# An autoencoder by Strassen-like products on one core: the eight form preparations of each run one per step instead of spread over twelve

## The chip, the cores and the metric

The kernel runs on one core of one Trainium2 chip. The metric is the device time of one execution in microseconds (us), here a median of three runs. Five engines work at once, each through its own list of instructions in program order, and wait for one another only by semaphores: TensorE (PE in the rows), VectorE (DVE), ScalarE (ACT), GpSimd (POOL) and SyncE (SP), which here issues every DMA.

## The reference

x is 512 rows by 2 layers by 1024, and both weights are float32. The biases are small random vectors.

```python
B, L, D, F = (1024, 2, 1024, 4096)
f = jax.nn.relu(jnp.einsum('bld,ldf->bf', x, W_enc) + b_enc)
x_hat = jnp.einsum('bf,lfd->bld', f, W_dec) + b_dec
```

The B of these lines is that of the setup; the x that is passed has 512 rows. So there are two matrix products: 512 x 2048 by 2048 x 4096 with bias and ReLU, and 512 x 4096 by 4096 x 2048 with bias.

## The kernel before

Every product of float32 matrices is made of three products of rounded parts (high by high, low by high, high by low: lines 502 to 504), and each two-by-two block product is made with seven block products instead of eight. To this end both sides are first added and subtracted blockwise.

**Steps.** The work is a row of 16 chunks of 8 steps, 128 steps in all, numbered here 0 to 127 (`s` in the code). The chunks belong to six runs: enc1 (four chunks, steps 0 to 31), enc2 (four, 32 to 63), dec1 (two, 64 to 79), dec2 (two, 80 to 95), dec3 (two, 96 to 111), dec4 (two, 112 to 127). A step takes one slice of 128 along the contraction. In enc1, dec2 and dec3 it holds four block products (24 matmuls of 128x512), called a step of four here; in enc2, dec1 and dec4 three (18 matmuls), a step of three.

**What a step needs of VectorE and ScalarE.** The weights of a step are loaded by SyncE into one of four raw buffers (`w_raw`). VectorE adds the blocks of the next step (`w_sums(s + 1)`: three instructions in a step of four, one in a step of three), ScalarE rounds the weights to their high part (`hi(s, 0)`, `hi(s, 1)`), and VectorE subtracts to get the low part (`lo(s, 0)`, `lo(s, 1)`). Both parts lie in `w_split`, which has two step buffers: `hi` of step s waits until TensorE is done with step s - 2. So VectorE can be at most about one step ahead of TensorE.

**Forms.** The other side of the products, x or the activations, is prepared once for each run and pair of slices: `forms[:, i]` for i = 0 to 7. A form costs VectorE four instructions: two sums (`form_sums`, into `s_sum`) and two subtractions (`form_lo_direct`, `form_lo_sums`); and ScalarE two roundings (`form_his`). Step k of the first chunk of run r reads form (r, k), and all later chunks of the run read it again. Form (r, i) overwrites form (r - 1, i), which is read for the last time in step k = i of the last chunk of run r - 1. `form_step(r, i)` (line 72) gives the step in which each engine's list has it, and `FORMS_AT` turns that round. For run 0 it is i - 1.

**Take-outs.** After a chunk its sums are taken out of PSUM and combined in SBUF (`place`): by `copy_out` on ScalarE and by `take_out` on VectorE. They stand in VectorE's list in step k = 1 of the next chunk (after enc1 three in k = 1; after enc2 and dec4 four in k = 1; after dec2 and dec3 three in k = 1, two in k = 2, two in k = 3; after dec1 none). TensorE waits in step k = 0 of the next chunk for single ones of these before it overwrites their banks.

**VectorE's order within a step s** (lines 437 to 464): the four take-outs or the first one; the sums of a form; `w_sums(s + 1)`; `lo(s, 0)`; further take-outs of k = 1; `lo(s, 1)`; the subtractions of a form; the remaining take-outs. ScalarE's (lines 293 to 307): `hi(s, 0)`, `hi(s, 1)` with the copies between or behind them, then the two roundings of a form, then the transposed tiles with bias and activation. In the chunks that follow an enc2 or a dec4 chunk, TensorE also transposes eight groups of four 128x128 blocks.

**The second load of x.** The block of pair 7 is overwritten within enc1 and is loaded again for run 1, into the place that pair 4 leaves. SyncE issues that load (line 212) behind the weights of step `again = form_step(1, 4) + RAW` (line 207) and only once form (1, 4) is done; the weights of later steps are queued behind it.

Of the kernel before, what the change touches and what calls it, by code (L numbers as in the profile page):

```python
# [6 lines left out]
def autoencoder_kernel(nc, xT, w_enc, b_enc, w_dec, b_dec, outT):  # L7
# [34 lines left out]
    RUN_LAST = [PAIRS * max(n for n, ch in enumerate(CHUNKS) if ch[0] == r) for r in range(len(RUNS))]  # L42
# [27 lines left out]
             if n and (CHUNKS[n - 1][1] == "enc2" or CHUNKS[n - 1][1] == "dec4")]  # L70

    def form_step(r, i):
        return i - 1 if r == 0 else RUN_LAST[r - 1] + 2 + (11 * i + 3) // 7

    FORMS_AT = {}
    for r in range(len(RUNS)):
        for i in range(PAIRS):
            FORMS_AT.setdefault(form_step(r, i), []).append((r, i))
# [5 lines left out]
    with ExitStack() as ctx:  # L84
# [82 lines left out]
        def _(sp):  # L167
# [36 lines left out]
            for s in range(RAW, PAIRS):  # L204
                load_x(s, X_PLACE[s], x_loaded[s])
                load_w(s)
            again = form_step(1, 4) + RAW
            for s in range(PAIRS, STEPS):
                load_w(s)
# [356 lines left out]
```

## Time and profile before

| | |
|---|---|
| time, median of 3 runs | 693.06 us (692.59 to 694.87) |
| time of the profiled execution | 693.06 us |
| its span in the profile | 691.3 us |
| TensorE busy | 649.4 us (94%) |
| VectorE busy | 599.0 us (87%) |
| ScalarE busy | 339.2 us (49%) |
| chain that ended last | TensorE 68%, VectorE 25%, issue 4% |
| DMA | 126.90 MB, mean 184 GB/s |

The profile gives the busy time of each engine, who waited for whom, and each instruction with start and duration. An instruction of VectorE is shown until its result is written, and the next one starts before that; the distance from start to start is what one costs the engine. A matmul is shown with 0.39 us, but the next one starts sooner too. A row of the timeline joins neighbouring instructions of one form: "x2" behind it, with the time from the first start to the last end.

### The profile page before, as it was taken

What the parts mean: (1) busy time and instruction counts of PE and PEld (TensorE: products, weight loads), DVE (VectorE), ACT (ScalarE), POOL (GpSimd) and SP (SyncE); (2) the same over time, 40 slices, a digit from 0 to 9 for tenths busy, and PEclk for the clock granted to TensorE, in tenths of its full rate; (3) what the DMA queues carried; (4) which work ended last, traced back from release to release, by engine and by line L of the source; (5) the groups of instructions that cost most, each with busy time, mean ns of one, the idle gap of its engine ahead of it and who ended that gap; (6) DMA issues with size and microseconds to landing.
All of it is one profiled execution on the core that took longest, in us unless ns stands there. A gap on an engine that the chain in (4) does not pass through costs nothing.

```text
span 691.3 us, 7987 instructions
## 1 busy us (share of the span) xinstructions
PE 649.4 (94%) x2888; PEld 527.4 (76%) x2888; DVE 599.0 (87%) x773; ACT 339.2 (49%) x423; POOL 0.7 (0%) x6
## 2 busy tenths in 40 slices
PE   2989999999999999999999999998979998989996
PEld 0867888888878888888888888876757876767885
DVE  4999989879999858579994999999999999999844
ACT  3455335354564444556566665454444453454452
POOL 0000000000000000000000000000000000000000
PEclk9999999999999999999999999999999999999999
DMA  8966675665566564647455665654545554445524
GB/s 300 306 186 187 199 223 182 203 191 165 157 199 204 179 197 138 197 137 224 141 191 175 185 211 185 206 189 136 183 146 159 183 182 140 159 143 181 191 101 181
DMA packets 66518, 126.90 MB, mean 184 GB/s; under 512 B 4784, under 2 KB 4784, under 8 KB 66480
## 3 DMA queue, kind: packets, MB, share of 16 engines
q1 hardware_dynamic: 66480, 126.40, 56.9%
q8 instruction: 23, 0.38, 0.2%
q14 instruction: 15, 0.12, 0.1%
HBM read 122.18 MB, written 4.19 MB: 183 GB/s over the span
## 4 chain that ended last, share of the span: by engine, by line
PE 68%; DVE 25%; issue 4%; DMA 1%; ACT 1%; SPq 0%; DVEq 0%; ACTq 0%
PE sums L502 22%; PE sums L504 22%; PE sums L503 22%; DVE w_split L321 9%; DVE w_raw L321 5%; DVE place L321 5%; DVE forms L321 3%; PE sums L514 3%; DVE s_sum L321 3%; DMA w_raw<-w_enc 1%; ACT place L270 0%; ACT place L282 0%; ACT forms L250 0%; ACT w_split L232 0%; ACT forms L248 0%
## 5 line engine op out<-in xcount | busy, mean ns | idle before, releaser
L502 PE MATMUL sums<-w_split,forms 128*128 128x512 f32 x896 | 357.4, 399 | 34.8 <-DVE w_split L321 26.9
L232 ACT CAST w_split<-w_raw 128x1024 fp32r<-128x1024 f32 (+1 forms) x256 | 240.2, 945 | 297.1 <-PE sums L504 219.2
L504 PE MATMUL sums<-w_split,forms 128*128 128x512 f32 x896 | 352.0, 393 | 0.0
L503 PE MATMUL sums<-w_split,forms 128*128 128x512 f32 x896 | 351.8, 393 | 0.0
L321 DVE TENSOR_TENSOR w_split<-w_raw,w_split 128x1024 fp32r<-128x1024 f32 (+1 forms) x256 | 268.8, 1086 | 61.1 <-ACT w_split L232 61.0
L502 PEld LDWEIGHTS sums<-w_split,forms 128*128 128x128 f32 x896 | 169.8, 189 | 81.1 <-issue 29.6
L504 PEld LDWEIGHTS sums<-w_split,forms 128*128 128x128 f32 x896 | 169.8, 190 | 36.1
L503 PEld LDWEIGHTS sums<-w_split,forms 128*128 128x128 f32 x896 | 170.1, 190 | 33.5
L321 DVE TENSOR_TENSOR w_raw<-w_raw 128x512 f32<-128x512 f32 x256 | 176.2, 688 | 9.2 <-DMA w_raw<-w_enc 4.8
L321 DVE TENSOR_TENSOR place<-place,sums 128x1024 f32<-128x1024 f32 x28 | 32.5, 1214 | 8.1 <-PE sums L504 8.1
L321 DVE TENSOR_TENSOR place<-place 128x1024 f32<-128x1024 f32 x28 | 33.1, 1218 | 0.0
L321 DVE TENSOR_TENSOR forms<-s_sum,forms 128x512 fp32r<-128x512 f32 x48 | 32.8, 684 | 0.2
L321 DVE TENSOR_TENSOR s_sum<-place 128x256 f32<-128x256 f32 (+1 forms) x48 | 26.6, 554 | 5.1 <-DMA place<-xT 3.0
L270 ACT COPY place<-sums 128x1024 f32<-128x1024 f32 x26 | 26.4, 1017 | 8.5 <-PE sums L504 8.5
L321 DVE TENSOR_TENSOR forms<-place,forms 128x512 fp32r<-128x512 f32 (+1 forms) x48 | 26.5, 551 | 1.4 <-ACT forms L248 1.4
L514 PE MATMUL sums<-ident,place 128*128 128x128 f32 x192 | 26.0, 273 | 0.9 <-DVE place L321 0.9
L514 PEld LDWEIGHTS sums<-ident,place 128*128 128x128 f32 x192 | 22.7, 140 | 5.2 <-DVE place L321 1.3
L250 ACT CAST forms<-s_sum 128x512 fp32r<-128x512 f32 x24 | 14.9, 620 | 15.8 <-DVE s_sum L321 15.4
L246 ACT CAST forms<-s_sum 128x512 fp32r<-128x512 f32 x24 | 14.9, 620 | 14.1 <-DVE s_sum L321 14.0
L282 ACT ACTIVATE place<-sums,b_enc_sb 128x512 f32<-128x512 f32 x32 | 21.0, 682 | 0.0
L243 ACT CAST forms<-place 128x512 fp32r<-128x512 f32 x24 | 14.8, 616 | 2.2 <-DMA place<-xT 2.2
L321 DVE TENSOR_TENSOR s_sum<-s_sum 128x256 f32<-128x256 f32 x24 | 10.2, 425 | 0.8
(16 smaller groups left out, 47.7 us busy)
## 6 DMA issues: line engine op xcount, KB each, us to landing
w_raw<-w_enc SPq DMA_DIRECT2D x96, 512.0 KB, 5.0
w_raw<-w_dec SPq DMA_DIRECT2D x96, 512.0 KB, 4.5
w_raw<-w_enc SPq DMA_DIRECT2D x32, 256.0 KB, 3.0
w_raw<-w_dec SPq DMA_DIRECT2D x32, 256.0 KB, 2.7
place<-xT SPq DMA_DIRECT2D x9, 512.0 KB, 7.6
outT<-place SPq DMA_DIRECT2D x16, 256.0 KB, 2.2
b_enc_sb<-b_enc SPq DMA_DIRECT2D x1, 16.0 KB, 8.8
b_dec_sb<-b_dec SPq DMA_DIRECT2D x1, 8.0 KB, 9.3
```

The costliest lines, as they stand in the source:

```text
L232: nc.scalar.copy(split(s, q, 0), w_pos(s, 2 * q, n)).then_inc(hi_done, 1)
L243: nc.scalar.copy(forms[:, i, 0, 0:3:2, :], place[:, at:at + kh + 2:kh + 1, :]).then_inc(form_hi, 1)
L246: nc.scalar.copy(forms[:, i, 0, 1:4:2, :], s_sum[:]).then_inc(form_hi, 1)
L250: nc.scalar.copy(forms[:, i, 0, 0:3:2, :], s_sum[:]).then_inc(form_hi, 1)
L270: nc.scalar.copy(whole(dst), banks(p)).then_inc(copied, 1)
L282: nc.scalar.activation(place[:, at:at + 2, :], src, ACT.Relu, bias=b_enc_sb[:, col:col + 1]).then_inc(tile_out, 1)
L321: return nc.vector.tensor_tensor(out, a, b, op)
L502: nc.tensor.matmul(out, v_hi, w_hi, start=k == 0, stop=False)
L503: nc.tensor.matmul(out, v_lo, w_hi, start=False, stop=False)
L504: last = nc.tensor.matmul(out, v_hi, w_lo, start=False, stop=k == PAIRS - 1)
L514: last = nc.tensor.transpose(sums[:, bank, b * P:(b + 1) * P], src, ident[:])
```

## The change

One expression is changed, and with it the step in which VectorE and ScalarE have each form of runs 1 to 5, and the place of the second load of x in SyncE's queue:

```diff
     def form_step(r, i):
-        return i - 1 if r == 0 else RUN_LAST[r - 1] + 2 + (11 * i + 3) // 7
+        return i - 1 if r == 0 else RUN_LAST[r - 1] + i + 2
```

RUN_LAST[r - 1] is the first step of the last chunk of the run before. Counted from the first step of the new run, forms 0 to 7 stood at -6, -4, -3, -1, 0, 2, 3, 5 and now stand at -6, -5, -4, -3, -2, -1, 0, 1. `again` goes from 36 to 34. No instruction is added or removed, and the list of TensorE is the same.

VectorE's list around steps 90 to 92 (k = 2 to 4 of the last chunk of dec2; `s_sum` rows are a form's sums, `forms` rows its subtractions, `w_raw` the weight sums of the next step, `w_split` the low parts, `place` the take-outs), before:

```order
L321 TENSOR_TENSOR forms<-place,forms 128x2x256
L321 TENSOR_TENSOR forms<-s_sum,forms 128x2x256
L321 TENSOR_TENSOR place<-place 128x1024 x2
L321 TENSOR_TENSOR w_raw<-w_raw 128x512 x3
L321 TENSOR_TENSOR w_split<-w_raw,w_split 128x1024 x2
L321 TENSOR_TENSOR place<-place 128x1024 x2
L321 TENSOR_TENSOR s_sum<-place 128x256
L321 TENSOR_TENSOR s_sum<-s_sum,place 128x256
```

The same stretch after:

```order
L321 TENSOR_TENSOR forms<-place,forms 128x2x256
L321 TENSOR_TENSOR forms<-s_sum,forms 128x2x256
L321 TENSOR_TENSOR place<-place 128x1024 x2
L321 TENSOR_TENSOR s_sum<-place 128x256
L321 TENSOR_TENSOR s_sum<-s_sum,place 128x256
L321 TENSOR_TENSOR w_raw<-w_raw 128x512 x3
L321 TENSOR_TENSOR w_split<-w_raw,w_split 128x1024 x2
L321 TENSOR_TENSOR forms<-place,forms 128x2x256
L321 TENSOR_TENSOR forms<-s_sum,forms 128x2x256
L321 TENSOR_TENSOR place<-place 128x1024 x2
L321 TENSOR_TENSOR s_sum<-place 128x256
L321 TENSOR_TENSOR s_sum<-s_sum,place 128x256
```

Step 91, which had only weights and two take-outs, now holds form 1 of dec3 as well, and so does every step from 90 to 97.

VectorE's list from the end of step 64 to step 65 (k = 0 and 1 of the first chunk of dec1; the four `place` rows take out the last chunk of enc2), before:

```order
L321 TENSOR_TENSOR forms<-place,forms 128x256
L321 TENSOR_TENSOR forms<-s_sum,forms 128x2x256
L321 TENSOR_TENSOR place<-place,sums 128x1024 x4
L321 TENSOR_TENSOR w_raw<-w_raw 128x512
L321 TENSOR_TENSOR w_split<-w_raw,w_split 128x1024
L321 TENSOR_TENSOR w_split<-w_raw,w_split 128x512
```

After:

```order
L321 TENSOR_TENSOR forms<-place,forms 128x256
L321 TENSOR_TENSOR forms<-s_sum,forms 128x2x256
L321 TENSOR_TENSOR place<-place,sums 128x1024 x4
L321 TENSOR_TENSOR s_sum<-place 128x512
L321 TENSOR_TENSOR s_sum<-s_sum 128x256
L321 TENSOR_TENSOR w_raw<-w_raw 128x512
L321 TENSOR_TENSOR w_split<-w_raw,w_split 128x1024
L321 TENSOR_TENSOR w_split<-w_raw,w_split 128x512
```

The sums of form 7 now stand between the take-outs and the weights of step 65, where no form stood.

## Rows read from the trace of the kernel before

**Rows 1.** Groups with shapes apart: busy and mean ns, idle before, releasers.

```profile
L502 PE MATMUL sums<-w_split,forms 128*128 128x512 f32 x896 | 357.4, 399 | 34.8 <-DVE w_split L321 26.9 <-DVE place L321 7.0 <-ACT w_split L232 0.6
```

**Rows 2.** Timeline of VectorE, step 34 to 35: start, us, instruction, [idle before].

```profile
207.59 0.42 DVE L321 TENSOR_TENSOR forms<-place,forms 128x256 fp32r<-128x256 f32 x1
...
208.72 0.69 DVE L321 TENSOR_TENSOR s_sum<-place 128x512 f32<-128x512 f32 x1
...
209.79 0.69 DVE L321 TENSOR_TENSOR w_raw<-w_raw 128x512 f32<-128x512 f32 x1
210.39 1.82 DVE L321 TENSOR_TENSOR w_split<-w_raw,w_split 128x1024 fp32r<-128x1024 f32 x2
212.13 0.42 DVE L321 TENSOR_TENSOR forms<-place,forms 128x256 fp32r<-128x256 f32 x1
```

**Rows 3.** Timeline of VectorE, step 90.

```profile
462.68 0.42 DVE L321 TENSOR_TENSOR s_sum<-place 128x256 f32<-128x256 f32 x1
...
463.48 2.14 DVE L321 TENSOR_TENSOR w_raw<-w_raw 128x512 f32<-128x512 f32 x3
465.53 2.35 DVE L321 TENSOR_TENSOR w_split<-w_raw,w_split 128x1024 fp32r<-128x1024 f32 x2
467.80 0.69 DVE L321 TENSOR_TENSOR forms<-place,forms 128x512 fp32r<-128x512 f32 x1
...
469.00 2.35 DVE L321 TENSOR_TENSOR place<-place 128x1024 f32<-128x1024 f32 x2
```

**Rows 4.** Timeline of TensorE: first matmuls of steps 25, 26 and 35.

```profile
160.36 0.39 PE L502 MATMUL sums<-w_split,forms 128*128 128x512 f32 x1
...
165.79 0.39 PE L502 MATMUL sums<-w_split,forms 128*128 128x512 f32 x1
...
211.75 0.47 PE L502 MATMUL sums<-w_split,forms 128*128 128x512 f32 x1 [0.21 <-DVE w_split L321]
```

**Rows 5.** Timeline of VectorE: `lo(26, 0)` and `lo(26, 1)`.

```profile
163.24 2.35 DVE L321 TENSOR_TENSOR w_split<-w_raw,w_split 128x1024 fp32r<-128x1024 f32 x2
```

**Rows 6.** DMA issues of the page: KB each, median us to landing.

```profile
place<-xT SPq DMA_DIRECT2D x9, 512.0 KB, 7.6
```

**Rows 7.** Timeline of VectorE: low parts of step 58; take-outs at step 65.

```profile
311.51 1.82 DVE L321 TENSOR_TENSOR w_split<-w_raw,w_split 128x1024 fp32r<-128x1024 f32 x2
...
339.67 4.61 DVE L321 TENSOR_TENSOR place<-place,sums 128x1024 f32<-128x1024 f32 x4
```

**Rows 8.** Timeline of TensorE: first matmuls of steps 58 and 65.

```profile
314.12 0.48 PE L502 MATMUL sums<-w_split,forms 128*128 128x512 f32 x1
...
346.36 0.39 PE L502 MATMUL sums<-w_split,forms 128*128 128x512 f32 x1
```

**Rows 9.** Timeline of VectorE: low parts of step 74.

```profile
384.15 1.82 DVE L321 TENSOR_TENSOR w_split<-w_raw,w_split 128x1024 fp32r<-128x1024 f32 x2
```

**Rows 10.** Timeline of TensorE: first matmuls of steps 74 and 85.

```profile
387.27 0.39 PE L502 MATMUL sums<-w_split,forms 128*128 128x512 f32 x1
...
439.69 0.39 PE L502 MATMUL sums<-w_split,forms 128*128 128x512 f32 x1
```

**Rows 11.** Timeline of TensorE: first of step 90, fourth product of 96, step 100.

```profile
468.62 0.39 PE L502 MATMUL sums<-w_split,forms 128*128 128x512 f32 x1
...
514.61 0.50 PE L502 MATMUL sums<-w_split,forms 128*128 128x512 f32 x1 [3.74 <-DVE place L321]
...
536.22 0.47 PE L502 MATMUL sums<-w_split,forms 128*128 128x512 f32 x1 [2.01 <-DVE w_split L321]
```

**Rows 12.** Stretches: length, busy by engine, then granted clock, DMA share, GB/s.

```profile
515.00:518.40 3.40, 3.40 (x10) 2.62 (x9) 3.30 (x6) 1.08 (x2) 0.00 (x0) 0.50 0.44 120
```

**Rows 13.** Timeline of VectorE: low parts of step 106.

```profile
567.87 2.35 DVE L321 TENSOR_TENSOR w_split<-w_raw,w_split 128x1024 fp32r<-128x1024 f32 x2
```

**Rows 14.** Timeline of TensorE: first matmuls of steps 106 and 117.

```profile
570.71 0.39 PE L502 MATMUL sums<-w_split,forms 128*128 128x512 f32 x1
...
632.66 0.39 PE L502 MATMUL sums<-w_split,forms 128*128 128x512 f32 x1
```

## The prediction, as it was put on record before the changed kernel ran

> **What bounds the kernel now.** I read the groups first. TensorE's only idle time of size stands before L502, the first matmul of a product [rows 1]: 34.8 us, of which it waits 26.9 for the low parts of the weights (`w_split` on VectorE) and 7.0 for take-outs. The forms, which the change moves, are no releaser there at all: they are ready long before they are read. So the kernel is bound by TensorE for most of its length, and by VectorE's list wherever that falls behind. What a form costs is therefore not its own lateness but the lateness of the weights that stand behind it in VectorE's list. The rest is read from two timelines, VectorE's and TensorE's, around the five places where one run follows another.
>
> **Costs, start to start.** TensorE: a step of four is 165.79 - 160.36 = 5.44 us [rows 4], 24 matmuls of 0.227; a step of three, with 18, is 4.08. VectorE [rows 3]: a form's sums 463.48 - 462.68 = 0.80, three weight sums 465.53 - 463.48 = 2.05, two low parts of 1024 2.27 (1.13 each), a form's subtractions 469.00 - 467.80 = 1.20, a take-out 1.13 (four end after 4.61, the last write included [rows 7]). For the runs of three products [rows 2]: sums 1.07, one weight sum 0.60, low parts 1.74 (1.13 + 0.60), subtractions 0.94 where nothing of the next form follows at once. Where the sums of the next form stand right behind them, 0.19 is added (207.59 to 208.72 is 1.13 where 0.94 is work). So a form is 2.00, and 2.20 in every step of a row of forms.
>
> A step of four without a form costs VectorE 4.32 against TensorE's 5.44: 1.12 to spare. With a form it costs 6.51: 1.07 too much. A step of three costs 2.34 and has 1.74 to spare; with a form 212.13 - 207.59 = 4.54 [rows 2], 0.46 too much. The change puts a form into every one of eight steps in a row, where before two steps of five rested.
>
> **The lead.** I call lead the time from the end of `lo(s, 0)` to TensorE's start of step s. It cannot fall below about 0.15: 211.75 less (210.39 + 1.22), the duration 1.22 being 2.35 less 1.13 [rows 2, 4, 5]. A lead that would fall below is a stall of TensorE. From step to step it changes by TensorE's step less VectorE's interval between the two `lo`.
>
> **Run 1 (steps 26 to 34).** Lead at 26: 165.79 - 164.46 = 1.33 [rows 4, 5]. Step 27: 1.33 + 5.44 - 6.51 = 0.26. Step 28 would be -0.81: a stall of 0.96. Steps 29 and 30: 1.07 each. At 31 VectorE sums the first weights of three (interval 5.06): 0.53; at 32, 0.91; at 33 (4.08 against 4.54), 0.45. Between `lo(33, 0)` and `lo(34, 0)` stand three take-outs, the half low part, the subtractions of form 7, a weight sum and a low part: 3.40 + 0.60 + 0.94 + 0.60 + 1.13 = 6.67, so 0.45 + 4.08 - 6.67 = -2.14: a stall of 2.29. Together 5.4. Before, steps 26 to 35 took 45.96 [rows 4] where nine free steps (six of four, three of three) are 44.88: 1.1 of stall, all behind the late forms. **Net +4.3.**
>
> **Run 2 (58 to 65).** Here TensorE also transposes, which leaves VectorE time: 58 to 64 take 28.04, that is 346.36 - 314.12 [rows 8] less the 4.2 that step 64 takes at least. Six steps with a form cost VectorE 27.24. The lead at 58 is 314.12 - 312.73 = 1.39 [rows 7, 8], so it is 2.2 at 64 and there is no stall yet. But then come half a low part 0.60, subtractions 0.94, four take-outs 4.54, the sums of form 7 1.07, 0.60 and 1.13: 8.88 up to `lo(65, 0)`. TensorE starts step 65 at -2.2 + 8.88 + 0.15 = 6.8 after step 64, where it took 4.2. **Net +2.6.** Behind it only weights follow.
>
> **Run 3 (74 to 82).** Lead at 74: 387.27 - 385.37 = 1.90 [rows 9, 10]. Four steps of 0.46: 1.44, 0.98, 0.52, 0.06 (a stall of 0.09 at 78). Steps 79 and 80 have three weight sums ahead of a step of three (interval 5.98): 1.90 each. Step 81: 1.07; 82: 0.07. Together 5.0. Before, 74 to 85 took 52.42 [rows 10] where six steps of three and five of four are 51.68: 0.7. **Net +4.3.**
>
> **Run 4 (90 to 100).** Lead at 90: 1.87 [rows 3, 11]. Intervals to 91 and 92, each with a form and two take-outs: 1.13 + 1.20 + 2.27 + 0.80 + 2.05 + 1.13 = 8.58, stalls of 1.42 and 3.14. Then 1.07 at each of 93 to 96. Step 96 starts at 468.62 + 32.64 + 8.84 = 510.1. Its fourth product waits for the third take-out: from the end of `lo(96, 0)` 1.13 + 1.20 + 1.13 + 0.80 + 2.05 + 1.13 + 2.27 = 9.71, so at 519.8 instead of 514.61 [rows 11], 5.2 later. What follows hides part: before, TensorE was ready for step 100 at 536.2 - 2.2 and waited for two more late forms. Those are gone now (VectorE would have `lo(100, 0)` at 538.4), and TensorE's own way from the fourth product, 19.4 long with a stretch of half clock in it, ends at 539.2. **Net +2.9**, or +2.2 where VectorE's time decides.
>
> **Run 5 (106 to 116).** Lead at 106: 1.62 [rows 13, 14]. 107: interval 8.59, stall 1.68; 108: 3.15; 109 and 110: 1.07 each; 111 and 112 none (interval 5.06); 113: interval 0.60 + 0.94 + 1.13 + 1.07 + 0.60 + 1.13 = 5.47, stall 0.63; 114 (two take-outs, the last subtractions): 1.46; 115 and 116 (two take-outs each, 4.60): 0.52 each. Together 10.1. Before, 106 to 117 took 61.95 where six of four and five of three are 53.04: 8.9. **Net +1.2.** The same four forms and seven take-outs are paid either way; only the rest in the steps of three is lost.
>
> **The sum.** 4.3 + 2.6 + 4.3 + 2.9 + 1.2 = 15.3 us. Runs later than 117 and run 0 keep their lists. The profiled execution has 693.06 us, 1.8 over its span and equal to the median of the runs; the sum is put on top of that: **708.4 us**.
>
> **What costs nothing.** ScalarE has the same forms in the same steps; it is half busy, and its roundings wait for VectorE's sums, which are late with the rest. A form's overwrite waits for TensorE's step s - 2, for which `hi(s, 1)` has waited just before, so no wait is new. The second load of x moves two steps up, and its consumer four: form (1, 4) ends at about 192.6 in the new timeline (step 30 at 190.65, less 0.15, plus 1.13 and 0.94), and the sums of form 7 are due at 202.1 (step 32 at 201.5, less 0.9, plus 0.60 and 0.94). That leaves 9.5 us for a transfer with a median of 7.6 [rows 6]. A landing after 11 instead would make VectorE stand for 1.5. The weights of step 35, queued behind it, wait for `lo(31, 1)` anyway, which comes later than form (1, 4).
>
> **Duration or distance.** The distance between starts is shorter than the duration: 2.27 for two low parts whose row says 2.35, and 6.51 for a step whose single durations add up to about 6.7; I took the distances [rows 2, 3]. The Trainium skill, "VectorE: DVE Perf Modes", section "The DRAIN you can't avoid", says that the next VectorE operation does not start until the pipeline of the one before is empty, which taken strictly would price each instruction by its full duration. By it the ten or so additional late steps with a form would each cost 0.2 more and the sum would be about 2 us higher; the trace's starts disagree with the strict reading.
>
> **Rivals.**
> (a) *More half clock.* After the 3.74 us of idle at 514.61 TensorE ran at clock 0.50, its level of 1.2 GHz, from 515.0 to 518.4 [rows 11, 12], which costs up to 1.7. The stalls of 2.29 at step 34, of about 2.6 at 64 to 65 and the two of 1.90 at steps 79 and 80 lie between that and smaller ones, and the sum holds no half clock behind them. Where VectorE stays the bound, as at 92 and 108, the loss is hidden; behind 34, 65 and after a longer stall at 96 it is not. One or two more such stretches give 710 to 713.
> (b) *Part of the lag is covered.* If VectorE finds the 0.19 between forms filled, or if TensorE's old stalls behind copies (as in step 80) go too, each of the five terms falls by 0.5 to 1.5: 701 to 705.5.
> (c) *No effect.* The lead that VectorE has in front of each stretch, at most 5.4 us by the two buffers, might cover the row of forms: 693. Against it: the leads of 1.3 to 1.9 in the rows, since take-outs of the same chunk have just eaten them.
> (d) *Faster.* The forms in steps +2, +3 and +5 of a new run, behind its take-outs, are gone, and with them old stalls: 1.1 in run 1, 0.7 in run 3, about 2.2 at step 100, and in run 5 four of the 8.9. That alone gives 8 us less, 685. It decides if a step of four with a form costs VectorE less than 5.44; the rows say 6.51. The Trainium skill, "Perfetto Trace Analysis", section "Optimization Strategy", advises to make the dependencies of the contended engine start sooner, which the change does for forms; the row of waits names the weights, and these start later.
>
> **How the numbers follow.** Forecast (706 to 710): 0.60. (a): 0.17. (b): 0.15. (c): 0.04. (d): 0.04. The range takes the forecast, most of (a) and the nearer part of (b): 703 to 712. A change within 0.3%, about what a measurement of this kernel can tell from none, is 691.0 to 695.1: 0.04; slower 0.92; faster 0.04.
>
> **What would show it.** TensorE's idle before L502 grows from 34.8 to about 48, all of the growth behind `w_split` and `place` on VectorE. The first matmul of step 35 comes at about 216, 4.3 later than 211.75; step 65 about 7 later than 346.36; step 85 about 11 later than 439.69; step 100 about 14; step 117 about 15. Inside run 4 the fourth product of step 96 waits over 5 us. VectorE's and ScalarE's busy times stay. The prediction is wrong if the idle of VectorE before a crossing turns out to be movable (leads above 3 at steps 28 to 30), or if an added wait of ScalarE or of the second x load appears.

## The result and the profile after

The changed kernel takes 709.46 us (median of four runs, 708.26 to 711.91) against 692.83 before: 1.0241 times the time, 95% interval 1.0221 to 1.026. That is 16.6 us more; 708.4 had been forecast. The profiled execution of the changed kernel has a span of 708.2 us, 16.9 over the 691.3 of before.

The group of L502 in the view of groups with shapes apart, which answers to [rows 1]:

```profile
L502 PE MATMUL sums<-w_split,forms 128*128 128x512 f32 x896 | 358.3, 400 | 48.9 <-DVE w_split L321 37.5 <-DVE place L321 9.5 <-ACT w_split L232 1.7
```

TensorE's idle time before L502 rose from 34.8 to 48.9 us (about 48 was forecast), 10.6 of the 14.1 behind the low parts of the weights, 2.5 behind take-outs. No form appears as a releaser, before or after. The remaining 1.1 the view puts behind ScalarE's rounding of the weights (`ACT w_split`, 0.6 before, 1.7 after). After, it is the one wait ahead of step 80:

```profile
422.47 2.35 DVE L321 TENSOR_TENSOR w_split<-w_raw,w_split 128x1024 fp32r<-128x1024 f32 x2
...
423.94 0.47 PE L502 MATMUL sums<-w_split,forms 128*128 128x512 f32 x1 [1.73 <-ACT w_split L232]
```

The rounding that ends at 423.94 is that of step 81, for which step 80 does not wait in the code. Both roundings of step 80 ended at 418.65, and its low part `lo(80, 0)` ended at 423.69 (422.47 and 1.22). So this wait too is one for a low part on VectorE.

The timeline of TensorE after, at the steps that [rows 4, 8, 10, 11, 14] show of before. These are the starts of steps 26, 34, 35; 58, 64, 65; 74, 85; 90, the fourth product of 96, 100; 106, 117:

```profile
165.33 0.39 PE L502 MATMUL sums<-w_split,forms 128*128 128x512 f32 x1
...
211.55 0.47 PE L502 MATMUL sums<-w_split,forms 128*128 128x512 f32 x1 [2.05 <-DVE w_split L321]
...
217.33 0.39 PE L502 MATMUL sums<-w_split,forms 128*128 128x512 f32 x1
...
319.64 0.48 PE L502 MATMUL sums<-w_split,forms 128*128 128x512 f32 x1
...
349.38 0.47 PE L502 MATMUL sums<-w_split,forms 128*128 128x512 f32 x1 [1.71 <-DVE place L321]
...
354.45 0.47 PE L502 MATMUL sums<-w_split,forms 128*128 128x512 f32 x1 [0.71 <-DVE w_split L321]
...
395.52 0.39 PE L502 MATMUL sums<-w_split,forms 128*128 128x512 f32 x1
...
452.31 0.39 PE L502 MATMUL sums<-w_split,forms 128*128 128x512 f32 x1
...
481.26 0.39 PE L502 MATMUL sums<-w_split,forms 128*128 128x512 f32 x1
...
532.42 0.51 PE L502 MATMUL sums<-w_split,forms 128*128 128x512 f32 x1 [4.53 <-DVE place L321]
...
551.87 0.39 PE L502 MATMUL sums<-w_split,forms 128*128 128x512 f32 x1
...
586.24 0.39 PE L502 MATMUL sums<-w_split,forms 128*128 128x512 f32 x1
...
649.59 0.39 PE L502 MATMUL sums<-w_split,forms 128*128 128x512 f32 x1
```

Each crossing of runs can be read from two starts, so that what happened earlier drops out:

| stretch | before | after | more | forecast |
|---|---|---|---|---|
| run 1, steps 26 to 35 | 45.96 | 52.00 | 6.0 | 4.3 |
| run 2, steps 58 to 65 | 32.24 | 34.81 | 2.6 | 2.6 |
| run 3, steps 74 to 85 | 52.42 | 56.79 | 4.4 | 4.3 |
| run 4, steps 90 to 100 | 67.60 | 70.61 | 3.0 | 2.9 |
| run 5, steps 106 to 117 | 61.95 | 63.35 | 1.4 | 1.2 |

Together 17.4. Step 26 itself started 0.5 earlier in this execution (165.33 against 165.79), and between the stretches hardly anything changes, which gives the 16.9 of the spans.

VectorE's timeline after, from the low parts of step 92 to those of step 93:

```profile
495.35 2.35 DVE L321 TENSOR_TENSOR w_split<-w_raw,w_split 128x1024 fp32r<-128x1024 f32 x2
497.62 0.68 DVE L321 TENSOR_TENSOR forms<-place,forms 128x512 fp32r<-128x512 f32 x1
...
499.01 0.43 DVE L321 TENSOR_TENSOR s_sum<-place 128x256 f32<-128x256 f32 x1
...
501.87 2.35 DVE L321 TENSOR_TENSOR w_split<-w_raw,w_split 128x1024 fp32r<-128x1024 f32 x2
```

From one low part to the next, 495.35 to 501.87, a step of four with a form takes 6.52 us: the interval of the prediction, against 5.44 for TensorE. The subtractions and the following sums of a form, 497.62 to 499.01, take 1.39 instead of 1.20.

The one term that is off is run 1. The view by stretches after, behind the stall of step 34 (columns as in [rows 12]):

```profile
212.25:215.65 3.40, 3.40 (x10) 2.62 (x9) 2.70 (x4) 0.00 (x0) 0.00 (x0) 0.50 0.64 202
215.70:220.00 4.30, 4.30 (x20) 3.55 (x19) 2.43 (x3) 1.67 (x2) 0.00 (x0) 1.00 0.62 207
```

At clock 0.50 the matmuls follow each other at 0.43 us, and eight start within the 3.4 us; at 1.00 they follow at 0.23. (The counts of the view also take in matmuls that only reach into a stretch.) No wait stands ahead of step 35, so the loss stays.

### The profile page after: what moved, and what is told of

The parts are those of the page before. It is cut to its first block, busy times and chain, and to the rows that moved or that the text cites. A ratio compares the mean times of both kernels' runs of the same rounds, so it can differ in the third digit from the quotient of the medians.

```text
span 708.2 us, 7987 instructions
## 1 busy us (share of the span) xinstructions
PE 652.3 (92%) x2888; PEld 526.5 (74%) x2888; DVE 600.4 (85%) x773; ACT 339.7 (48%) x423; POOL 0.7 (0%) x6
## 4 chain that ended last, share of the span: by engine, by line
PE 50%; DVE 41%; issue 7%; DMA 1%; ACT 1%; SPq 0%; DVEq 0%; ACTq 0%
PE sums L502 16%; PE sums L504 16%; PE sums L503 16%; DVE w_split L321 15%; DVE w_raw L321 7%; DVE forms L321 7%; DVE s_sum L321 6%; DVE place L321 6%; PE sums L514 2%; DMA w_raw<-w_enc 1%; ACT w_split L232 0%; ACT place L270 0%; ACT place L282 0%; DVEq L348 0%; DVE place L471 0%
## 5 line engine op out<-in xcount | busy, mean ns | idle before, releaser
L502 PE MATMUL sums<-w_split,forms 128*128 128x512 f32 x896 | 358.3, 400 | 48.9 <-DVE w_split L321 37.5
L502 PEld LDWEIGHTS sums<-w_split,forms 128*128 128x128 f32 x896 | 169.7, 189 | 98.0 <-issue 34.3
L321 DVE TENSOR_TENSOR s_sum<-s_sum,place 128x256 f32<-128x256 f32 x24 | 10.2, 426 | 0.8
```

The costliest lines, as they stand in the source:

```text
L321: return nc.vector.tensor_tensor(out, a, b, op)
L502: nc.tensor.matmul(out, v_hi, w_hi, start=k == 0, stop=False)
```

## The experiments

The theory (A): each crossing pays on its own, because VectorE's list, with a form in each step of a row, is late with the weights that stand behind the forms; run 1 pays a stretch of half clock on top. The rivals: the lags add up over several runs (B); or it isn't VectorE's time but ScalarE's earlier roundings, the waits between the two or the earlier load of x (C).

### One run at a time

Five kernels have the new place in one run only. The edit for run 1, with 2, 3, 4, 5 in place of 1 for the others:

```diff
     def form_step(r, i):
+        if r == 1:
+            return RUN_LAST[r - 1] + i + 2
         return i - 1 if r == 0 else RUN_LAST[r - 1] + 2 + (11 * i + 3) // 7
```

> Forms of run 1 alone stand one per step from step 26 (so the second load of x is early too); the other four runs as before. Theory A (each crossing pays on its own, by VectorE's list, plus a stretch of half clock of TensorE behind the stall at step 34): about 6.0 us slower than before, step 35 some 6 us later counted from step 26. Theory A without the half clock: 4.3. Rival B (the cost of the full change comes from lags that add up over several runs): under 2 us. Rival C (the early load of x or ScalarE's earlier roundings do it): a wait of VectorE or ScalarE on a DMA or on each other appears at step 33.

> Forms of run 2 alone stand one per step from step 58. Theory A: +2.7 us, all of it between the starts of steps 63 and 66, where the take-outs wait behind form 6 and the weights of step 65 behind form 7. Rival B: about 0, since VectorE has 1.7 us to spare in every step of three.

> Forms of run 3 alone stand one per step from step 74. Theory A: +4.4 us, reached at steps 79 to 82. Rival B: under 2 us.

> Forms of run 4 alone stand one per step from step 90. Theory A: +2.9 us at step 101, after +4.4 at step 96 and more at 97, part of which comes back at step 100, where before two late forms stood. Rival B: the old stalls of this crossing cover it, within 1 us of before.

> Forms of run 5 alone stand one per step from step 106. Theory A: +1.3 us; the stalls move from steps 114 and 115 up to 107 to 110. Rival B: 0 or faster, since the stretch of half clock at step 115 goes.

| kernel | time | before beside it | ratio, 95% interval |
|---|---|---|---|
| run 1 | 699.3 | 693.85 | 1.0074 (1.0048 to 1.0101) |
| run 2 | 696.04 | 693.85 | 1.0031 (1.0019 to 1.0043) |
| run 3 | 697.85 | 693.85 | 1.0053 (1.0039 to 1.0067) |
| run 4 | 696.88 | 693.5 | 1.0054 (1.004 to 1.0069) |
| run 5 | 694.46 | 693.5 | 1.0021 (1.001 to 1.0032) |

The five surpluses add up to 0.0233 of the time, against 0.0241 for the change as a whole: the crossings pay each on its own, and rival B falls, for each single run too. By medians it is 16.0 us of the 16.6. TensorE's timelines show the same place by place. With the row in run 2 alone, the starts of steps 58, 64 and 65:

```profile
313.44 0.48 PE L504 MATMUL sums<-w_split,forms 128*128 128x512 f32 x1
...
343.19 0.47 PE L504 MATMUL sums<-w_split,forms 128*128 128x512 f32 x1 [1.72 <-DVE place L323]
...
348.25 0.47 PE L504 MATMUL sums<-w_split,forms 128*128 128x512 f32 x1 [0.73 <-DVE w_split L323]
```

58 to 65 takes 34.81 us, to the hundredth the changed kernel's. The larger part, 1.72, is idle ahead of step 64 and ends with a take-out.

With the row in run 3 alone, steps 74 and 85 (56.78; the changed kernel 56.79):

```profile
388.15 0.39 PE L504 MATMUL sums<-w_split,forms 128*128 128x512 f32 x1
...
444.93 0.39 PE L504 MATMUL sums<-w_split,forms 128*128 128x512 f32 x1
```

With the row in run 4 alone, steps 90 and 100 (70.40; 70.61):

```profile
468.94 0.39 PE L504 MATMUL sums<-w_split,forms 128*128 128x512 f32 x1
...
539.34 0.39 PE L504 MATMUL sums<-w_split,forms 128*128 128x512 f32 x1
```

With the row in run 5 alone, steps 106 and 117 (63.26; 63.35):

```profile
570.52 0.39 PE L504 MATMUL sums<-w_split,forms 128*128 128x512 f32 x1
...
633.78 0.39 PE L504 MATMUL sums<-w_split,forms 128*128 128x512 f32 x1
```

### Run 1 and the clock

With the row in run 1 alone, the starts of steps 26, 34 and 35:

```profile
167.13 0.39 PE L504 MATMUL sums<-w_split,forms 128*128 128x512 f32 x1
...
213.35 0.47 PE L504 MATMUL sums<-w_split,forms 128*128 128x512 f32 x1 [2.04 <-DVE w_split L323]
...
217.52 0.39 PE L504 MATMUL sums<-w_split,forms 128*128 128x512 f32 x1
```

And the stretch behind its stall in the view by stretches:

```profile
213.30:216.70 3.40, 3.35 (x15) 2.82 (x16) 3.40 (x5) 0.68 (x2) 0.00 (x0) 1.00 0.52 151
```

26 to 35 takes 50.39 us, 4.4 more than before and not 6.0. The stall is the same as in the changed kernel, 2.04 against 2.05, but here TensorE kept its full clock. (The time of this kernel is 5.5 us above before by medians, 5.1 by the ratio, between the two; only the profiled execution shows where its clock fell.) So 4.4 is what the lateness of the weights costs in run 1, and the remaining 1.6 of the changed kernel's 6.0 is the stretch of half clock, which the same stall brings or doesn't bring. Two kernels fill this stall, one on the row in run 1 alone, one on the changed kernel:

```diff
                 n, k = s // PAIRS, s % PAIRS
+                if s == 34:
+                    pe.wait_ge(summed, SUMMED[3] + 1)
+                    for _ in range(WARM):
+                        nc.tensor.matmul(sums[:, 7, :], zeros[:, 0:P], zeros[:], start=True, stop=True)
                 multiply(s)
```

> As the kernel with the row in run 1 alone, and TensorE makes eight matmuls of zeros into an idle bank in the stall before step 34 (1.8 us of the 2.3 us stall). Theory A: no stretch of half clock behind step 34, so about 1.7 us faster than the row in run 1 alone, some 4.3 us slower than before. Rival: the half clock does not cost anything net because VectorE is the bound there anyway; then the same time as the row in run 1 alone, or slower by what the zeros take beyond the stall.

> The changed kernel, and TensorE makes eight matmuls of zeros into an idle bank in the stall before step 34. Theory A: in the profile of the changed kernel the stall of 2.05 us at step 34 was followed by a stretch of half clock that cost 1.7 us; with the stall filled there is none, and the time is 0.8 to 1.7 us less than the changed kernel's 709.46 (ratio to before 1.0241), since in some executions the same stall is followed by none anyway: ratio 1.0215 to 1.023. Rival (the size of the first term was wrong by itself and the clock adds nothing): ratio 1.024 or more, and step 35 still 6 us later than before, counted from step 26.

On run 1 alone: 697.91 us, ratio 1.0046 (1.0033 to 1.006), against 699.3 and 1.0074 without the filling. On the changed kernel: 709.58, ratio 1.0228 (1.0211 to 1.0245), against 709.46 and 1.0241 (1.0221 to 1.026); the 0.8 to 1.7 us less that I expected are not there in the medians. Starts of steps 26, 34 and 35 in the filled changed kernel:

```profile
165.85 0.39 PE L502 MATMUL sums<-w_split,forms 128*128 128x512 f32 x1
...
212.08 0.47 PE L502 MATMUL sums<-w_split,forms 128*128 128x512 f32 x1 [0.29 <-DVE w_split L321]
...
216.24 0.39 PE L502 MATMUL sums<-w_split,forms 128*128 128x512 f32 x1
```

The idle of 2.05 is down to 0.29, the clock stays full, and 26 to 35 takes 50.39, as in run 1 alone. So in the trace the first term is 4.4 without and 6.0 with the half clock. In the times the gain is not shown: both ratios are lower, by 0.0028 and 0.0013, but the intervals overlap, and the unfilled row in run 1 had no half clock in its own profile. How often the stretch comes stays open.

### The forms' own time taken away

```diff
                 if RUNS[r][1]:
-                    add(s_sum[:, 0, :], place[:, at + kh + 1, :], place[:, at + 1, :],
+                    add(s_sum[:, 0, :w], place[:, at + kh + 1, :w], place[:, at + 1, :w],
                         ALU.subtract).then_inc(form_begun, 1)
```

and so in all of VectorE's form instructions of runs 1 to 5, with w = 8. So 248 of each 256 columns of these sums and low parts are left out.

> The kernel before with the four VectorE instructions of every form of runs 1 to 5 cut to 8 of 256 columns each (the rest of these sums and low parts is left as it was), at their old places. Theory A: the stalls that hang on forms go; those that hang on take-outs alone (steps 88, 96, 104) stay. 10 to 18 us faster than before, about 675 to 683.

> The changed kernel with the same cut of VectorE's form instructions. ScalarE's roundings, the early load of x and all waits are those of the changed kernel. Theory A (the 16.6 us are VectorE's time for forms in a row): the two thin kernels agree within 1.5 us. Rival C (ScalarE's roundings, the waits for them or the place of the load of x): the thin changed kernel is still 5 us or more slower than the thin kernel before.

675.31 us for the kernel before (ratio to the full one 0.9737, 0.9723 to 0.9752) and 676.91 for the changed one (0.9763, 0.9746 to 0.9779). The groups of the thin changed kernel, one sum of the forms on VectorE and ScalarE's roundings:

```profile
L246 ACT CAST forms<-s_sum 128x512 fp32r<-128x512 f32 x24 | 14.9, 619 | 12.4 <-DVE s_sum L321 12.4
...
L321 DVE TENSOR_TENSOR s_sum<-place 128x16 f32<-128x16 f32 x24 | 4.2, 173 | 1.8
```

A sum that took 690 ns takes 173, ScalarE's roundings are as long as ever. Of the change's 16.6 us 1.6 are left, a tenth of a microsecond more than I had allowed; the intervals of the two ratios overlap, and the two profiled spans are 674.0 before and 674.1 changed. The instructions are not free even so (mean 173 ns), and they still stand in a row. Rival C, which wanted 5 us or more here with the same roundings, waits and early load, falls: about nine tenths of the loss is VectorE's time for the forms.

### The same rows, later

```diff
     def form_step(r, i):
+        if r in (2, 4, 5):
+            return RUN_FIRST[r] + i - 1
```

> Forms of runs 2, 4 and 5 stand one per step too, but five steps later: from the last step of the old run to k = 6 of the new one; runs 1 and 3 as before. Tells whether it is the row itself that costs or its place. Theory A (what costs is the row where VectorE's list is short of time, ahead of or beside take-outs): run 2 costs about 1.3, run 4 about 0.3, run 5 0.8 or less, together 1 to 3 us slower than before, against 7.0 for the same three rows at the early place. Rival (eight in a row cost the same wherever they stand): about 7 us slower.

695.79 us, ratio 1.0031 (1.0018 to 1.0044): 2.3 us over before, where the three early rows alone cost 6.7 in the traces and 6.5 in the times. So a row of eight is not bad by itself; what it costs depends on what else VectorE has there. In its timeline, steps 90, 100 and 106:

```profile
470.49 0.39 PE L504 MATMUL sums<-w_split,forms 128*128 128x512 f32 x1
...
534.84 0.77 PE L504 MATMUL sums<-w_split,forms 128*128 128x512 f32 x1 [2.87 <-DVE w_split L323]
...
573.89 0.39 PE L504 MATMUL sums<-w_split,forms 128*128 128x512 f32 x1
```

90 to 100 takes 64.35, 3.3 less than before, since the take-outs of steps 90 and 91 have no form beside them; and 90 to 106 takes 103.40, 1.3 more than the 102.09 of before [rows 11, 14], where I had said 0.3. So 4.6 are lost from step 100 to 106. The forms now meet the take-outs of steps 97 to 99, which ends in the wait of 2.87 ahead of step 100, and a stretch of half clock lies across steps 104 and 105, where the kernel before has none:

```profile
565.60:568.90 3.30, 3.30 (x9) 2.52 (x9) 3.23 (x5) 0.66 (x1) 0.00 (x0) 0.50 0.26 86
```

How much each of the two took was not separated.

### Wider spread instead of a row

```diff
+    AT = [[-6, -5, -3, -1, 1, 4, 5, 6],
+          [-6, -4, -3, -1, 0, 2, 3, 5],
+          [-6, -5, -3, -1, 1, 3, 4, 6],
+          [-6, -5, -4, -2, 0, 2, 4, 6],
+          [-6, -4, -2, -1, 0, 1, 5, 6]]
+
     def form_step(r, i):
-        return i - 1 if r == 0 else RUN_LAST[r - 1] + 2 + (11 * i + 3) // 7
+        return i - 1 if r == 0 else RUN_FIRST[r] + AT[r - 1][i]
```

> Forms spread wider and set by hand for each run by what VectorE has to spare: run 1 at -6 -5 -3 -1 1 4 5 6 from its first step, run 3 at -6 -5 -3 -1 1 3 4 6, run 4 at -6 -5 -4 -2 0 2 4 6, run 5 at -6 -4 -2 -1 0 1 5 6; run 2 as before. Theory A: 1.1 us less in run 1 (no stall at steps 34 and 35), about 0.6 less in run 3, 1 in run 4, 2.5 in run 5: 3 to 6 us faster than before, 687 to 690. Rival (the old spread was as good as any; stalls only move): within 1 us of before.

686.91 us, ratio 0.991 (0.9896 to 0.9925): a version that beats the kernel before by 6.6 us, a little more than expected, and the changed one by 22.5. Its TensorE at steps 26, 35; 74, 85; 90, 106, 117:

```profile
165.01 0.39 PE L508 MATMUL sums<-w_split,forms 128*128 128x512 f32 x1
...
209.91 0.39 PE L508 MATMUL sums<-w_split,forms 128*128 128x512 f32 x1
...
385.47 0.39 PE L508 MATMUL sums<-w_split,forms 128*128 128x512 f32 x1
...
437.15 0.39 PE L508 MATMUL sums<-w_split,forms 128*128 128x512 f32 x1
...
466.08 0.39 PE L508 MATMUL sums<-w_split,forms 128*128 128x512 f32 x1
...
569.16 0.39 PE L508 MATMUL sums<-w_split,forms 128*128 128x512 f32 x1
...
626.46 0.39 PE L508 MATMUL sums<-w_split,forms 128*128 128x512 f32 x1
```

Runs 1 and 3 now take 44.90 and 51.68 us, which is TensorE's own time without a stall (44.88 and 51.68). Run 4, where I expected a gain of 1, looks like a loss, 90 to 106 takes 103.08 against 102.09, and run 5 like a gain of 4.7 (57.30 against 61.95). So I put run 4 back:

> The wider spread set by hand in runs 1, 3 and 5, runs 2 and 4 as before: in the wide version run 4 alone lost 1.0 us and runs 1, 3 and 5 won 1.1, 0.7 and 4.6. Theory A (crossings pay on their own): 6.4 us faster than before, plus or minus the clock of TensorE in run 4, some 686.5, no worse than the wide version. Rival: the loss in run 4 was paid back in run 5, and the time is 1 us or more above the wide version.

688.65 us, ratio 0.9923 (0.9909 to 0.9937), 1.7 us above the other by medians, as the rival said. The intervals of the two ratios overlap, so the reading rests on the traces, one of each kernel. Steps 90, 106 and 117:

```profile
466.27 0.39 PE L508 MATMUL sums<-w_split,forms 128*128 128x512 f32 x1
...
568.39 0.39 PE L508 MATMUL sums<-w_split,forms 128*128 128x512 f32 x1
...
628.69 0.39 PE L508 MATMUL sums<-w_split,forms 128*128 128x512 f32 x1
```

Without the new place in run 4, run 4 takes 102.12 and run 5, with the very same list, 60.30 instead of 57.30. The waits ahead of steps 107 and 108 are 0.44 and 1.95 there, none and 1.08 in the wide version: when TensorE was late at step 106, VectorE had gone ahead, and part of the delay came back. In the wide version a stretch of half clock lay just before step 106, and in the other one lay behind the wait at step 108:

```profile
561.35:564.70 3.35, 3.35 (x10) 2.58 (x9) 3.25 (x6) 1.61 (x3) 0.00 (x0) 0.50 0.48 142
...
583.60:586.90 3.30, 3.30 (x9) 2.60 (x8) 3.23 (x5) 0.50 (x1) 0.00 (x0) 0.50 0.56 178
```

Over both runs, 90 to 117, it is 160.38 against 162.42. How much of these 2.0 is the list of run 4 and how much where the half clock fell was not separated.

## Why the prediction was right, and where it missed

**The bound.** Right. TensorE's added idle is behind the weights and take-outs on VectorE, and never behind a form; the 1.1 us that the view puts down to ScalarE is such a wait as well, as shown above. With the forms' time cut, the changed kernel falls by 32.6 us (709.46 to 676.91) and the kernel before by 17.5 (692.83 to 675.31), to nearly the same time.

**The costs and the lead.** The intervals held to a few hundredths: 6.52 for a step of four with a form where 6.51 was used. Four of the five terms came within 0.2 us (2.6, 4.4, 3.0, 1.4 against 2.6, 4.3, 2.9, 1.2), each of them again in a kernel of its own (2.6, 4.4, 2.8, 1.3). Even the partial return in run 4 was there: the fourth product of step 96 lies 51.16 us behind the start of step 90, against 45.99 before, 5.2 later as worked out, and at step 100 3.0 are left.

**The term that was mis-sized: run 1.** The step "Together 5.4 ... Net +4.3" measured 6.0 in the changed kernel's trace. Without half clock it is 4.4, as three other traces show; the other 1.6 are the mechanism of rival (a), which was named for just this stall but was put at nothing in the sum. It is also most of why the starts named under "What would show it" came later than forecast: step 65 was 8.1 later than before, step 85 12.6, step 100 15.7 and step 117 16.9, where 7, 11, 14 and 15 were forecast. With the half clock the working would have given 710.0 instead of 708.4, and the median came between. Of the other stalls it named, those of runs 2 and 3 brought no half clock in the profiled execution, and the one behind step 108 was hidden behind VectorE, as said.

**Smaller misses.** In run 2 I put all of the delay between steps 64 and 65. The trace has 1.71 of idle ahead of step 64 and 0.71 ahead of 65: the first product of step 64 already waits for the second take-out, and not only the third product for the fourth. The sum was not touched, as both wait for the same row of instructions. And the wait at the fourth product of step 96, told as "over 5 us", is 4.53: the working gives 5.6 for the step (519.8 less 510.1 and the 4.08 of three products), the trace has 5.4, of which 0.6 fall ahead of the third product, and the rows count idle time from the shown end of the matmul before. The working also says that two steps of five rested before; over the whole spread it is four of twelve. No term uses that.

**Duration or distance.** The strict reading would have put 2 us on top. The Trainium skill, "VectorE: DVE Perf Modes", section "The DRAIN you can't avoid", has the next operation wait for an empty pipeline, and adds that one that is not held starts earlier. The trace agrees with the addition: here a subtraction with a duration of 1.22 us is followed after 1.13, and a row of them gives the intervals above. The distances between starts were the right price.

**What was to cost nothing.** Right as far as the traces tell. The second load of x was issued at 192.2 in the changed kernel, and no wait of VectorE for it appears. Where VectorE waited for x at all:

```profile
DVE s_sum L321 <- DMA place<-xT: 3.1, 1, 3.1
```

That is one wait, as before, at the start of the kernel, and ScalarE has one there too (2.2 us, before and after).

**The rivals.** (b), that part of the lag is covered, is out at each crossing; (c) and (d) fall with the single runs, each of which is slower. What (d) saw is real, though: the wide version gets 6.6 us out of the late forms by moving them away from take-outs, and not into a row.

## What to carry to other kernels

A preparation that is ready 8 to 37 us before its use, as the forms were in the kernel before, still sets the time, if it stands in the list of an engine that also feeds the bound engine step by step: price its place by what stands behind it there. Count for each step what the feeding engine needs and what the bound engine takes, carry the lead from step to step, and put extra work where there is something to spare (here 1.12 and 1.74 us a step) and no other extra work; a row of forms that each cost 2.2 us overdraws any lead of 1 to 2 us at once. A gain or loss of one stretch must be read together with the next one, since a late consumer gives the feeder time that is paid back later.

## What the runs showed of the hardware

The same stall of TensorE (2.05 and 2.04 us of idle at step 34) was followed by 3.4 us at clock 0.50 in one execution and by none in another of a kernel with the same instructions up to there. The wait of 2.87 us ahead of step 92 did the same: no half clock behind it in the changed kernel, and a stretch of it with the row in run 4 alone, whose lists there are the same:

```profile
496.80:500.00 3.20, 3.20 (x15) 2.63 (x16) 3.06 (x6) 1.29 (x3) 0.00 (x0) 1.00 0.24 67
...
485.70:489.00 3.30, 3.30 (x9) 2.54 (x8) 3.09 (x7) 0.62 (x1) 0.00 (x0) 0.50 0.55 179
```

Here it cost nothing: steps 92 and 93 take 6.52 and 6.52 us in the changed kernel, 7.17 and 5.87 with the stretch, 13.04 both times, since VectorE was the bound. Step 34, behind which VectorE was not the bound, took 5.78 us with the stretch and 4.17 without. So the sum for a kernel with stalls of this size has an uncertainty of about 1.6 us for each that is not hidden.

The Trainium skill, "TensorE: Matmul & The Clock Gate", section "What's actually happening", says that the monitor's windows run free of the kernel's start. That the same stall can be followed by either clock agrees with it; the windows themselves no run here shows.
